# Reordering side work around a TensorE-bound transformer layer: GpSimd sums, activation sums, roundings and row work

### What does this kernel compute?

```python
def _weight_quant(w):
    scale = 1.0 / jnp.clip(jnp.mean(jnp.abs(w)), 1e-05)
    return jnp.clip(jnp.round(w * scale), -1.0, 1.0) / scale
def _act_quant(x):
    scale = 127.0 / jnp.clip(jnp.max(jnp.abs(x), axis=-1, keepdims=True), 1e-05)
    return jnp.clip(jnp.round(x * scale), -128.0, 127.0) / scale
def _bitlinear(x, w):
    return jnp.einsum('bsi,oi->bso', _act_quant(x), _weight_quant(w))

def attn(h):                 # h = layernorm(x), seen as (b, 2048, 1024) sequences
    q, k, v = h @ Wq.T, h @ Wk.T, h @ Wv.T          # 16 heads of 64
    scores = einsum('bhqd,bhkd->bhqk', q, k) / 8 + sparse_mask
    return (softmax(scores) @ v) @ Wo.T
def ffn(h):
    return _bitlinear(silu(_bitlinear(h, w_gate)) * _bitlinear(h, w_up), w_down)

x = x + attn(layernorm(x))
x = x + ffn(layernorm(x))
```

### Which lines change?

It changes the order of work and some waits; no product, sum or rounding is added or left out.

- GpSimd's 32 sums of the down weight (`d_sum`) are done four a step in steps 17 to 24 (one, two and one in the three parts of a step) instead of three or four a step in steps 17 to 26. A group of four waits for the two loads that it reads, and the loads come in the order of use.
- Pair 2's sums for column part 3 (`again_sums(2)`) move from step 25 to step 18, into a home of their own (`ssc`). The load of the first `x1r` buffer, which lies in the same place, waits for the end of step 26.
- The roundings of pair 0 (`y_round` on ScalarE, `h_round` on VectorE) stand elsewhere in steps 25 and 26; ScalarE's first silu in step 26 comes ahead of two copies; for pairs with no pair ahead the transposes are issued ahead of the loads.
- GpSimd's x sums are done with the last two S2 sums ahead of the last two S4 sums, and product S2 waits for six sums, not eight.
- In the first O pair VectorE does row sums and row maxima ahead of the evacuation, and GpSimd's `normalise(30)` goes ahead of `o_adds(0, 0)`.
- At the start of the gate and up products, waits for all evacuations of O pair 7 become waits for the evacuation of the bank in question.

```diff
--- before.py
+++ after.py
@@ -71,7 +71,7 @@
             [58 + k for k in range(6)], [])[d - 4]
 
 
-D_AT = (0, 3, 6, 9, 12, 16, 19, 22, 26, 29, 32)
+D_PART = (0, 1, 3, 4)
 
 
 N_PROJ = 168
@@ -192,6 +192,7 @@
         hs2 = (at("hs2a", [128, 2048], F16, o_qt + 4 * KB),
                at("hs2b", [128, 2048], F16, o_qt + 28 * KB))
         wdt = at("wdt", [128, 52 * KB], F8, o_xw)
+        ssc = at("ssc", [128, 1536], F16, o_wb0 + 28 * KB)
         ssb = [at("ssb%d" % k, [128, 512], F16, off)
                for k, off in enumerate((o_qt + 32 * KB, o_qt + 33 * KB, o_xw + 24 * KB))]
         hin = [at("hin%d" % k, [128, 1024], F32, o_wb0 + (16 + 4 * k) * KB)
@@ -425,7 +426,9 @@
         def again(p, name):
 
             k = ("S1", "S2", "S4").index(name)
-            return ssb[k][:, 0:512] if p % 2 else ss0[:, k * 512:(k + 1) * 512]
+            if p % 2:
+                return ssb[k][:, 0:512]
+            return (ssc if p == 2 else ss0)[:, k * 512:(k + 1) * 512]
 
         def h_raw(p):
             return hr[1 if p in (5, 7) else 0]
@@ -668,7 +671,7 @@
                         e.wait_ge(x1_st[1], 16 * 3)
                         e.wait_ge(ot_st[0], 16 * 12)
                         e.wait_ge(ot_st[1], 16 * 12)
-                        for k in range(4):
+                        for k in (KO[0], KO[2], KO[1], KO[3]):
                             e.dma_start(wd[k][:, 0:8192],
                                         td_scr.ap()[:, k * 8192:(k + 1) * 8192]
                                         ).then_inc(fd_ld[k], 16)
@@ -704,9 +707,10 @@
                     p, j = m // 8, m % 8
                     e.wait_ge(hq_d, m + 1)
                     more = chunk(m)[2] != 3 and load_no(m) + 3 < 48
-                    if more and j >= 2:
+                    back = h_prev(p)
+                    ahead = j >= 2 and back is not None
+                    if more and ahead:
                         hin_load(load_no(m) + 3)
-                    back = h_prev(p)
                     if p == 5:
                         e.wait_ge(pUw, 7 * 30)
                     if back is not None:
@@ -715,7 +719,7 @@
                     e.dma_start(h_raw(p)[:, j * 1024:(j + 1) * 1024].rearrange(
                         "p (g k) -> p g k", g=8), hq[m % 3][:, 0:1024],
                         transpose=True).then_inc(ht_ld[j], 16)
-                    if more and j < 2:
+                    if more and not ahead:
                         hin_load(load_no(m) + 3)
 
                 for k in range(3):
@@ -725,9 +729,10 @@
                 x1r_load(1)
                 for no in range(3):
                     hin_load(no)
-                x1r_load(0)
                 for m in range(8):
                     h_transpose(m)
+                e.wait_ge(pUw, 7 * 27)
+                x1r_load(0)
                 for d in range(8):
                     if d == 5:
                         for m in range(48, 52):
@@ -807,7 +812,7 @@
                         if g:
                             t.wait_ge(ev_d, 5 * (g - 1) + 1)
                         if g % 12 == 0:
-                            t.wait_ge(xs_g, 8 * tt + 8)
+                            t.wait_ge(xs_g, 8 * tt + 6)
                             t.wait_ge(xt_a, 8 * tt + 8)
                             t.wait_ge(xt_d, 12 * tt + 8)
                     elif s == 2:
@@ -828,6 +833,8 @@
                             t.wait_ge(mw_d, 1)
                     elif s == 5:
                         t.wait_ge(ev_d, 5 * g + 2)
+                        if g % 12 == 0:
+                            t.wait_ge(xs_g, 8 * tt + 8)
                     else:
                         t.wait_ge(wt_g, 4 * g + 4)
                         t.wait_ge(ev_d, 5 * g + 3)
@@ -1130,7 +1137,7 @@
                                     t.wait_ge(ud_d, 4 * back + 3)
                             elif name == "P2":
                                 if s == 0:
-                                    t.wait_ge(o_d, 6 * NP)
+                                    t.wait_ge(o_d, 6 * 7 + (2 if gate else 1))
                                 elif gate:
                                     t.wait_ge(gd_d, 3 * (s - 1) + 1)
                                 else:
@@ -1148,6 +1155,8 @@
                             elif name == "P5":
                                 if n == 3 and 1 <= p < 7:
                                     t.wait_ge(sr_d, 3 * p - 1)
+                                if s == 0:
+                                    t.wait_ge(o_d, 6 * 7 + (5 if gate else 6))
                                 if s and gate:
                                     t.wait_ge(gd_d, 3 * s)
                                 if s and not gate:
@@ -1597,16 +1606,16 @@
                                             wo7[:, S1 * 2048:(S1 + 1) * 2048],
                                             wo7[:, S3 * 2048:(S3 + 1) * 2048],
                                             ALU.subtract).then_inc(wt_d, 1)
-                        if s:
-                            o_evac(i, s - 1)
-                        elif i:
-                            o_evac(i - 1, 6)
                         if i == 0:
                             if 1 <= s <= 4:
                                 row_sum(28 + s - 1)
                             if s < 4:
                                 row_max(28 + s)
-                        elif s < 6:
+                        if s:
+                            o_evac(i, s - 1)
+                        elif i:
+                            o_evac(i - 1, 6)
+                        if i and s < 6:
                             ln2(2 * (i - 1) + s // 3, s % 3)
                         if i == 3 and s == 6:
                             a_sums(0)
@@ -1627,7 +1636,7 @@
                     a11, a12 = ar[:, a0:a0 + 512], ar[:, a0 + 512:a0 + 1024]
                     s3, a22 = ar[:, a0 + 1024:a0 + 1536], ar[:, a0 + 1536:a0 + 2048]
                     s1, s2, s4 = [again(p, k) for k in ("S1", "S2", "S4")]
-                    v.wait_ge(pUw, 7 * (16 if p == 1 else 23 + p))
+                    v.wait_ge(pUw, 7 * (14 + 2 * p if p < 3 else 23 + p))
                     v.tensor_tensor(s2, a22, s3, ALU.subtract).then_inc(sr_d, 1)
                     v.wait_ge(sr_d, 3 * p - 2)
                     v.tensor_tensor(s1, s2, a11, ALU.add).then_inc(sr_d, 1)
@@ -1683,7 +1692,6 @@
                     if 1 <= s <= 26:
                         late_max(s - 1, 2)
                     if s == 26:
-                        h_round(3)
                         h_round(4)
                     v.wait_ge(pGw, 7 * s + 2)
                     v.wait_ge(es_a, 6 * s + 1)
@@ -1707,8 +1715,6 @@
                         late_max(s - 1, 3)
                     if s == 25:
                         h_scale(0)
-                    if s == 26:
-                        h_round(5)
                     if s >= 27:
                         h_sum3(s - 26)
                     if s == 31:
@@ -1740,13 +1746,14 @@
                                 xn2[s // 2][:, 0:1024])
                     if s == 25:
                         h_round(0)
+                        h_round(1)
                     if s == 26:
-                        h_round(6)
+                        h_round(5)
                     if s == 31:
                         h_round(49)
                     if s == 16:
                         again_sums(1)
-                    if s == 25:
+                    if s == 18:
                         again_sums(2)
                     v.wait_ge(pUw, 7 * s + 6)
                     v.wait_ge(si_a, 4 * s + 3)
@@ -1755,9 +1762,9 @@
                     v.wait_ge(ud_d, 4 * s + 3)
                     h_max(s, 1, 0)
                     if s == 25:
-                        h_round(1)
+                        h_round(2)
                     if s == 26:
-                        h_round(7)
+                        h_round(6)
                     if s == 31:
                         h_round(50)
                     if s >= 27:
@@ -1830,11 +1837,12 @@
                         a_sums((0, 4, 0, 5, 6)[s])
                 step(24)
                 step(25)
-                h_round(2)
+                h_round(3)
                 for d in range(8):
                     if d < 6:
                         step(26 + d)
                         if d == 0:
+                            h_round(7)
                             h_sum3(0)
                             h_sums(0)
                         if d == 5:
@@ -2094,26 +2102,28 @@
                         silu_last(s - 1)
                     a.wait_ge(pGw, 7 * s + 1)
                     if s == 0:
-                        a.wait_ge(o_d, 6 * NP)
+                        a.wait_ge(o_d, 6 * 7 + 1)
                     else:
                         a.wait_ge(gd_d, 3 * (s - 1) + 2)
                     snap(0, pb[GX[x]])
                     a.wait_ge(pUw, 7 * s + 1)
                     if s:
                         a.wait_ge(ud_d, 4 * (s - 1) + 2)
+                    else:
```

(67 more changed lines are left out.)

### Where does the old version spend its time?

The page is one execution under the profiler, slowest core; times in us unless marked ns, Lnnn a source line. Parts: engine busy times, 40 slices in busy tenths (PEclk is TensorE's granted clock), DMA queues, the critical chain, the costliest instruction groups (busy, mean ns, idle before and its releaser), DMA issues.

```text
span 1574.8 us, 24534 instructions; the slowest of 8 cores (1568.4 to 1574.8 us)
## 1 busy us (share of the span) xinstructions
PE 1520.2 (97%) x7266; PEld 710.6 (45%) x7266; DVE 836.0 (53%) x1417; ACT 678.9 (43%) x1037; POOL 693.1 (44%) x560
## 2 busy tenths in 40 slices
PE   4999999999999999999899999999999987999999
PEld 3445454544545445454444444444444433444444
DVE  7123232445545353443467767765565576666663
ACT  3335444344434334342244433544545454454541
POOL 4213232321533232332547783768988863222221
PEclk9999999999999999999999999999999998999999
DMA  9775758467385767678379965223242248888894
GB/s 293 193 211 139 216 165 239 153 184 251 93 229 171 197 186 197 191 185 254 121 224 287 300 204 174 88 96 140 94 183 86 85 145 164 213 205 207 215 242 131
DMA packets 162913, 289.32 MB, mean 184 GB/s; under 512 B 93136, under 2 KB 105680, under 8 KB 157664
## 3 DMA queue, kind: packets, MB, share of 16 engines
q1 hardware_dynamic: 153344, 241.21, 53.7%
q0 software_dynamic: 9120, 46.14, 9.8%
q10 hardware_dynamic: 320, 0.41, 0.1%
HBM read 201.73 MB, written 62.91 MB: 168 GB/s over the span
## 4 chain that ended last, share of the span: by engine, by line
PE 86%; DMA 4%; DVE 4%; issue 2%; DVEq 1%; ACT 1%; POOL 1%; SPq 0%; ACTq 0%; POOLq 0%
PE pb L789 36%; PE pb L1104 23%; PE pb L1221 12%; PE pb L1042 8%; PE pb L901 2%; DMA ot<-wd 2%; PE pb L882 2%; PE pb L863 1%; DMA wo<-wo 1%; PE pb L929 1%; DVEq L1241 1%; PE pb L942 1%; DMA xin<-x 0%; PE pb L854 0%; DMA hr<-hq 0%
## 5 line engine op out<-in xcount | busy, mean ns | idle before, releaser
L789 PE MATMUL pb<-xw,wb 128*128 128x512 f32 x1344 | 613.3, 599 | 4.6 <-POOL xw L2249 4.0
L789 PEld LDWEIGHTS pb<-xw,wb 128*128 128x128 f32 x1344 | 242.5, 190 | 256.9 <-issue 253.2
L2423 POOL TENSOR_TENSOR hst<-hst,sil 128x512 f32<-128x512 f32 x96 | 125.9, 1311 | 188.7 <-ACT sil L2072 185.9
L1042 PE MATMUL pb<-wo,cx 128*128 128x512 f32 x448 | 197.2, 596 | 1.3 <-ACT e L2035 1.0
L2069 ACT COPY eb<-pb 128x512 f32<-128x512 f32 x192 | 109.3, 583 | 122.4 <-PE pb L1104 106.5
L1042 PEld LDWEIGHTS pb<-wo,cx 128*128 128x128 f32 x448 | 83.9, 191 | 102.8 <-issue 102.1
L2019 ACT ACTIVATE to<-tr,cf 128x1024 fp8e4<-128x1024 f32 x72 | 82.7, 1148 | 102.8 <-DVE tr L1473 102.5
L1674 DVE TENSOR_REDUCE sc<-hst 128x1 f32<-128x512 f32 x128 | 87.0, 681 | 69.0 <-POOL hst L2423 65.6
L2072 ACT ACTIVATE sil<-sil,sc 128x512 f32<-128x512 f32 x96 | 69.3, 722 | 122.8 <-DVE sil L1769 85.7
L2012 ACT ACTIVATE tr<-tr 128x1024 f32<-128x1024 f32 x96 | 100.6, 1050 | 22.6 <-DMA tr<-wg 10.7
L2226 POOL TENSOR_TENSOR wb<-wb 128x512 f32<-128x512 f32 x24 | 32.0, 1335 | 120.5 <-DMA wb<-wk 61.0
(11 more groups left out here) (217 smaller groups left out, 2374.2 us busy)
## 6 DMA issues: line engine op xcount, KB each, us to landing
tr<-wg SPq DMA_DIRECT2D x64, 512.0 KB, 6.0
tr<-wu SPq DMA_DIRECT2D x64, 512.0 KB, 5.2
h_scr<-hst SPq DMA_DIRECT2D x48, 512.0 KB, 2.6
hin<-h_scr SPq DMA_DIRECT2D x48, 512.0 KB, 5.0
tr<-wd SPq DMA_DIRECT2D x40, 512.0 KB, 5.2
ot<-wd SPq DMA_DIRECT2D x24, 512.0 KB, 6.7
wb<-wk POOLq DMA_DIRECT2D x8, 1024.0 KB, 10.6
ctx_scr<-ct POOLq DMA_DIRECT2D x32, 256.0 KB, 4.7
```

Source lines behind the costliest of these rows:

```text
L789: mi = t.matmul(pb[BANK[bank]][:, 0:512], wt_[:, off:off + 128], xw[:, a_slot * 2048 + kc * 512: a_slot * 2048 + (kc + 1) * 512], start=fi ...
L1042: mi = t.matmul(pb[BANK[bank]][:, 0:512], cx[i % 2][:, off:off + 128], wo7[:, w0:w0 + 512], start=(kc == 0 and s in (0, 1, 3, 4)), stop=(k ...
L2423: p_.tensor_tensor(ap, ap, sil[k][:, 0:512], ALU.mult).then_inc(hm_g, 1)
```

### How fast was the old version?

| | before |
|---|---|
| time, median of 3 | 1582.33 us (1580.24 to 1658.73) |
| the profiled execution's own time | 1576.71 us |
| its span on the slowest core (core 5) | 1574.8 us |
| spans of the 8 cores | 1568.4 to 1574.8 us |
| TensorE busy | 1520.2 us, 97% |
| VectorE busy | 836.0 us, 53% |
| ScalarE busy | 678.9 us, 43% |
| GpSimd busy | 693.1 us, 44% |
| mean granted TensorE clock, core 5 | 0.993 |

### Did it help?

The change made the kernel slower by 1.2%.

A forecast was written before the change was run, and what follows sets the result against it. The prediction took TensorE, busy for 97% of the span, to bound the kernel. Its terms, 3.5 + 1 + 0.5 + 4.5 - 0.5 = 9 us (0.6%), gave 1573 us, with a range of 1566 to 1580.

The forecast's parts named there:

- The change can only win back time in which TensorE waits.: Whole kernel: TensorE is busy for 97% of the span and no arithmetic is removed, so only its waits can shrink.
- The x sums: First group's product 1 waits for six sums, not eight; of 4.0 us of TensorE waits, 3.5 us gained.
- The first O pair: Row work ahead of the evacuations brings normalised scores earlier; of a 4.2 us wait, partly set by weight loads, 1 us gained.
- the start of gate and up: Start of the gate and up products: earlier permissions for P2 gain about 0.5 us, an estimate.
- Steps 25 and 26: The 2.1 us wait for line 1753 goes, down's second-product wait of 5.6 us shrinks some 2.5 us; 4.5 us in all.
- The sums in step 18, with GpSimd's load: GpSimd's 11.85 us of work barely fits a 12.25 us step; its backlog and step 18's sums cost about 0.5 us.
- GpSimd past the step's length: Rival, steps 17 to 24: VectorE waits for GpSimd's products, TensorE loses 2 us a step, ending at 1589 us.

### Why was the prediction wrong: the removed wait kept TensorE's clock up?

**The main cause.** The change lets the second product of the first group of TensorE start when six of GpSimd's eight sums of activations (the x sums) are there, all S2 sums among them, and no longer waits for the last two S4 sums, which takes away a pause of TensorE at 37 to 43 us (2.7 us on five cores of the kernel before, 0.5 to 0.7 us on three). Without that wait the granted clock fell at 41 to 44 us on all eight cores from 1.00 to 0.81 and came back only at 203 to 207 us, though TensorE was busy all the time. Putting back only the number that this product waits for, with all else of the change kept, gave a clock of 1.00 and 1573.7 us, a ratio of 0.9952 (0.9933 to 0.9972) to the kernel before; the change as it stood took 1600.78 us, ratio 1.0115 (1.0081 to 1.0149). The part of the change that concerns these sums alone (their order and this wait), put into the kernel before, took 1606.31 us, ratio 1.0155 (1.0118 to 1.0193). That the loss comes from this wait, and its size, are thereby shown. The size can also be worked out: about 162 us at 0.81 lose 0.19 x 162 = 31 us, less some 3 us of waits saved, is 28 us; the first O product indeed came 27.8 us later (medians of the cores).

How the wait keeps the clock up is not shown. The length of a core's own pause does not settle it: with the order and the waits of these sums put back, six cores stood for only 0.5 to 0.8 us and kept 1.00; with the second product waiting for seven sums, two cores with pauses of 0.3 us and two with none fell, and one with none did not. No run moved the start of the product by other means. Nor is the wait a sure guard: in two of 13 executions of the kernel before, and in one of four with the sums put back, one pair of cores has a mean clock of 0.971 to 0.978 and spans of 1593.3 to 1609.7 us, as the fall leaves them; no trace of these was kept. With the second product waiting for six sums, at least six cores were at 0.978 or below in all eight executions.

0.81 is neither of the two levels of 1.2 and 2.4 GHz, which the rows show as 0.50 (for a few microseconds at a time, on every core of both kernels) and 1.00. The Trainium skill, "TensorE: Matmul & The Clock Gate", section "Seeing it yourself", names a peak-current limiter that takes a die to 13/16 of the clock, 81.2%; the level in the trace agrees. By that page of the Trainium skill the limiter holds a whole die for as long as the load lasts. Here the measurement decides otherwise: in one execution cores 4 and 5 fell while cores 6 and 7 of the same die stayed at 1.00, and the clock came back near 205 us under unbroken work. That the fall is one of current was not tried; that it follows from the shortened wait was.

**"The change can only win back time in which TensorE waits."** This is the step that failed. It took TensorE's speed for a constant, and put the cost of a lower clock at nothing. The runs showed a clock of 0.81 for some 160 us in its place, which made the first O product 27.8 us later where the prediction had a gain of 3.5 us up to there. A wait that ends early can cost more than its length.

**The x sums, 3.5 us gained.** The prediction had most of TensorE's two waits for GpSimd's sums of activations go. The size was nearly right where the clock held: with this part alone, the two cores that stayed at 1.00 reached the first O product 2.3 and 3.3 us earlier than before. On the six that fell it came 27 us later (770.8 against 743.7 us, medians).

**The first O pair, 1 us, and the start of gate and up, 0.5 us.** Row work ahead of the evacuations and narrower waits were to gain this. The O pairs together became shorter by 3.8 us (212.6 to 208.8), and by 3.7 us (208.9) with the x sums put back, so the sum of the two was undersized; in the kernel with only the number of the wait put back the median was 212.2 us, so the size is not certain. With the x sums put back, on core 6, the wait of 3.1 us for normalised scores went away wholly, and the one of 1.4 us for the last evacuation left a wait of 0.5 us for a copy of ScalarE.

**Steps 25 and 26, 4.5 us.** The prediction had a wait of 2.1 us in step 25 fall away and the wait for the second product of down shrink by 2.5 us. The first term was undersized and the second had the wrong sign. With the x sums put back, core 6's timeline of the end of this stretch (the last gate and up products of step 26, the first of down, the second of down):

```profile
1288.95 1.03 PE L1109 MATMUL pb<-wg,ssc 128*128 128x512 fp8e4 x4
1289.81 1.03 PE L1109 MATMUL pb<-wu,ssc 128*128 128x512 fp8e4 x4
1290.67 3.62 PE L1228 MATMUL pb<-wd,hr 128*128 128x512 fp8e4 x16
1302.29 2.29 PE L1228 MATMUL pb<-wdt,hs2a 128*128 128x512 fp8e4 x5 [8.00 <-DVE hs2a L1664]
```

In the kernel before the same core waited in steps 25 and 26 four times, 1.61, 0.63, 2.14 and 2.71 us, and afterwards had two of 0.70 and 0.91 us: 5.5 us less where 2.1 were forecast. Two products just behind the 2.14 us wait had run at 1.86 and 1.70 us instead of 1.03, too. But the wait for the second product of down was forecast to shrink by 2.5 us, and grew, 7.1 to 8.0 us on this core: TensorE arrives at down 9.9 us earlier (1290.67 instead of 1300.52 us), but the last rounding begins only 8.0 us earlier (1294.70 instead of 1302.68 us), and it, its transpose and the S2 sum still end the wait.

**The sums in step 18, with GpSimd's load, 0.5 us lost.** Undersized: these sums, moved there from step 25, cost 3.7 us. Core 6 with the x sums put back, VectorE and GpSimd in step 18, then TensorE:

```profile
1184.77 0.41 DVE L1638 TENSOR_TENSOR ssc<-ar 128x512 f16<-128x512 f16 x1
1185.27 1.26 POOL L2434 TENSOR_TENSOR hst<-hst,sil 128x512 f32<-128x512 f32 x1 [0.44 <-ACT sil L2078]
1185.28 1.52 DVE L1640 TENSOR_TENSOR ssc<-ssc,ar 128x512 f16<-128x512 f16 x1
1186.49 2.19 POOL L2447 TENSOR_TENSOR wd<-wd 128x1024 fp8e4<-128x1024 fp8e4 x1
1186.73 2.22 DVE L1641 TENSOR_TENSOR ssc<-ar,ssc 128x512 f16<-128x512 f16 x1
```

```profile
1192.37 1.51 PE L1109 MATMUL pb<-wgt,ss 128*128 128x512 fp8e4 x4 [1.97 <-ACT eb L2075]
1193.67 1.91 PE L1109 MATMUL pb<-wut,ss 128*128 128x512 fp8e4 x4
1195.38 1.43 PE L1109 MATMUL pb<-wg,ss 128*128 128x512 fp8e4 x4
1196.65 1.03 PE L1109 MATMUL pb<-wu,ss 128*128 128x512 fp8e4 x4
```

```profile
1193.00:1196.00 3.00, 3.00 (x9) 1.06 (x7) 1.28 (x3) 1.57 (x3) 3.00 (x3) 0.50 0.45 175
```

The same kind of sum takes VectorE 0.41 us alone and 1.52 and 2.22 us beside an instruction of GpSimd, ending 0.27 us after that one ends. VectorE then evacuates its bank late, a copy of ScalarE comes behind that, TensorE waits 1.97 us, and the three products behind the wait are slower by 1.8 us together: the granted clock was 0.50, the lower of the two levels, from 1193 to 1196 us. The Trainium skill, "GPSIMD Engine Reference", section "1. Specifications", has the two engines share their SBUF interfaces, with contention when VectorE reads two SBUF inputs; the rows agree. The cost of this move was read from the trace only, not measured by undoing it alone.

**GpSimd past the step's length, the rival named.** With four sums and three products of gate by up a step GpSimd might have fallen behind and cost 2 us a step. It did not come. Its operations took 2.01 us and 1.27 us, as read, and beside four sums a step TensorE kept its pace; from the chain of work that ended last, core 3 of the kernel after, four times the 56 matmuls of a step:

```profile
1261.03 12.25 PE pb L1111 x56
1273.29 12.25 PE pb L1111 x56
1285.55 12.25 PE pb L1111 x56
1297.81 12.26 PE pb L1111 x56
```

The sum of the waits was thus about right, but partly by luck: behind the first O product 1 + 0.5 + 4.5 - 0.5 = 5.5 us were forecast, and the medians of the parts gained 3.8 + 4.5 - 1.2 - 0.3 = 6.8 us, because gains that were too small in the forecast made up for the wait that grew and for the dearer sums. With a pause of at most 1.0 us left, four cores that escaped the low clock took 1562.2 us (median), 9 us less than the cores before (1571.3). The outcome was decided by the one quantity that the sum left out.

### What carries over to other kernels?

The removal of a wait may cost far more than its length when it joins two stretches of dense work on all cores at once: look at the granted clock of the hundred microseconds behind it before you book the gain, and compare instruction counts of equal stretches, since a busy engine at 0.81 looks the same as one at 1.00. A bundle of small reorderings should be timed part by part: here one part lost 28 us and hid 6.8 us of gain of the others. And a short operation of VectorE put beside long ones of GpSimd may take several times its own length; price it by the rows of the place that it moves to.

### What did the runs show of the hardware that was not expected?

- Whether the second product waited for six or for eight sums, a matter of 0.5 to 2.7 us of TensorE at 37 to 43 us of the program, decided whether its clock was 0.81 or 1.00 for the next 160 us: with six it fell on 14 of 16 profiled cores (1600.13 and 1605.69 us), with eight on none of 24 (1576.71, 1569.43 and 1576.72 us). It fell once, between 41 and 46 us, or not at all.
- It does not take a long pause on every core: with the order and the waits of the sums put back, six cores stood for only 0.5 to 0.8 us and none fell. With pauses of at most 1.0 us on all of them (1598.4 us), half of the cores fell. Why these and not the others stays open.
- The fall hit all cores, or cores 0 to 5, or cores 0 to 3, and ended on all at 203 to 207 us, with TensorE still busy without a gap. It came by pairs of cores (0 and 1, 2 and 3, and so on): in the three profiled executions with a fall, both cores of a pair fell or neither did, and the low stretch had the same length on both, 159.0 to 164.0 us.
- A sum of VectorE on 128x512 took 0.41 us alone and 1.52 and 2.22 us beside instructions of GpSimd of 1.26 and 2.19 us.
